# Reordering TensorE's work inside a slot of a fused attention and feed-forward layer: first half of the context directly behind the scores

## Chip, cores and metric

The kernel runs on 1 core of one Trainium2 chip. The metric is the device time of one execution in microseconds (us); the kernel before takes 118.5 us, the median of 3 runs (118.3 to 118.55).

## What is computed

One post-norm transformer layer in fp32. The input x is (8, 256, 128): 8 sequences of 256 tokens, width 128.

```
qkv    = x @ w_qkv.T + b_qkv                    # 16 heads of 8
scores = q @ k.T / sqrt(8), only |i - j| <= 8   # sliding window
ctx    = softmax(scores) @ v
x1     = layernorm(x + ctx @ w_out.T + b_out)
W1     = sum_k softmax(fc1_logits)[k] * A1[k] @ B1[k]     # 32 primitives of rank 64
W2     = sum_k softmax(fc2_logits)[k] * A2[k] @ B2[k]
out    = layernorm(x1 + gelu(x1 @ W1) @ W2)
```

## The kernel before

Each engine has its own instruction list, written out by hand; semaphores tie them together. The work on the 8 sequences is a pipeline of slots. TensorE's slot b (b = 0 to 6, the loop at L430) works on several sequences at once:

- `scores(b + 1)` (L324, L329): 4 matmuls that lay the mask into PSUM, then 32 small products on 32-row tiles of the array (64 records in the trace: each fp32 product leaves two).
- `project_out(b - 1)` (L357): context of sequence b-1 times w_out. It needs VectorE's turned context `cT` (L670).
- `compose(n)`: n chunks of the sum over primitives that makes W1 and W2. A plain chunk is one fp32 matmul of 512 columns (L388, two records). Of the chunks 14 to 31 every other pair is split into three fp32r matmuls (L380 to L382); these come in the last `compose(2)` of a slot.
- `attend(b, 0)` and `attend(b, 1)` (L346): the two halves of probabilities times values, 32 small products each (64 records) on 32-column tiles of the array. The first half waits for both turned halves of the probabilities (VectorE, L648), for the placed values `vx` (ScalarE, `place_v`, L525; semaphore `v_placed`) and for the normalised context of the sequence before (VectorE, L663).
- `turn_x1(b - 2)` (L367): turns the first layer norm's result into PSUM bank 4. It waits until q and k of sequence b+2 have been read from that bank, by `place_k` on ScalarE (L518).
- `values(b + 1)` (L313), and `project(b + 3)` (L302, L303): v, and q and k, of later sequences.

ScalarE's list is also fixed. Its part of slot b is `place_q` (L512), the exponentials of one half (L531), `place_k` (L518), `copy_x1T` (L547, which waits for `turn_x1`), the rounding of one chunk (L539, L540, L543), the exponentials of the other half, the rounding of a second chunk, in slot 2 alone the copy of W1 (L582), and `place_v(b + 1)` (L525), whose result TensorE's next slot needs:

```
if b >= 2:
    copy_x1T(b - 2)
...
if b >= 0:
    place_v(b + 1)
```

VectorE's part of slot b is: normalise and turn the context (L661, L663, L670), row maxima and shift of one half of the scores (L640, L642), `add_residual(b - 1)` (L679, waits for `project_out`), the other half of the scores, `split_x1T(b - 2)` (L693, waits for `copy_x1T`), `turn_v` (L656), and the two turns of the probabilities (L648).

After slot 6, TensorE runs the first feed-forward matmuls (L399 to L401), `attend(7, 0)` (waits for the normalised context of sequence 6), and the end phase.

Of the kernel before, what the change touches and what calls it, by code (L numbers as in the profile page):

```python
# [52 lines left out]
def block_kernel(nc, x, xt, w_qk_t, small, v_masks, late, weights, out):  # L53
# [4 lines left out]
    with ExitStack() as ctx:  # L58
# [3 lines left out]
        def sem(name):  # L62
            return ctx.enter_context(nc.semaphore(name))
# [110 lines left out]
        rowb_made = sem("rowb_made")  # L174
# [114 lines left out]
        def _(pe):  # L289
            done_chunks = [0]  # L290

            def project(b):
                if b == 0:
                    pe.wait_ge(wqk_loaded, 16)
                elif b >= 2:

                    pe.wait_ge(qk_placed, (NQ + 1) * (b if b > 2 else 1))
                pe.wait_ge(xT_loaded[b], 16)
                if b >= 5:
                    pe.wait_ge(x1T_split, b - 4)  # L300
                xb = xT[:, b, HALO:HALO + S]
                pe.matmul(q_ps(b), wqkT[:, 0, :], xb, start=True, stop=True).then_inc(qk_ready, 1)  # L302
                pe.matmul(k_ps(b), wqkT[:, 1, :], xb, start=True, stop=True).then_inc(qk_ready, 1)  # L303

            def values(b):
                if b == 0:
                    pe.wait_ge(v_masks_loaded, 16)
                    pe.wait_ge(xT_cleared, 2)
                if b >= 1:
                    pe.wait_ge(v_turned, b)  # L310
                if b >= 2:
                    pe.wait_ge(z_added, b - 1)
                pe.matmul(v_ps, wvT, xT[:, b, :], start=True, stop=True).then_inc(v_ready, 1)  # L313

            def scores(b):
                if b == 0:
                    pe.wait_ge(masks_made, 4)
                    pe.wait_ge(kx_cleared, 1)
                else:
                    pe.wait_ge(shifted, 2 * b)  # L320
                pe.wait_ge(qk_placed, (NQ + 1) * (b + 1))
                for j in range(NQ):
                    r = slice(QB * j, QB * (j + 1))
                    pe.matmul(s_ps[:, j, :], pick_bf[r, :], band_bf[r, :, :], start=True, stop=False,  # L324
                              skip_group_check=True)
                for m in range(BLOCKS):
                    for j in range(NQ):
                        r = slice(QB * j, QB * (j + 1))
                        mm = pe.matmul(s_ps[:, j, m * KW:(m + 1) * KW], qx[r, m, :, :], kx[r, m * QB:m * QB + KW],  # L329
                                       start=False, stop=(m == BLOCKS - 1), skip_group_check=True)  # L330
                        if m == BLOCKS - 1 and j % 2 == 1:
                            mm.then_inc(scored, 1)

            def attend(b, half):
                if half == 0:
                    pe.wait_ge(p_turned, 2 * (b + 1))
                    pe.wait_ge(v_placed, NQ * (b + 1))
                    if b == 0:
                        pe.wait_ge(vx_ones, 2 * NQ)
                    else:  # L340
                        pe.wait_ge(normalised, b)
                for m in range(half * BLOCKS // 2, (half + 1) * BLOCKS // 2):
                    for j in range(NQ):
                        o = cx_ps[QB * j:QB * (j + 1), m * NQ * (HD + 1):(m + 1) * NQ * (HD + 1)]
                        for w in range(2):
                            mm = pe.matmul(o, pT[:, b % 2, j, m, w, :], vx[:, b % 2, m + w, j, :, :],  # L346
                                           start=(w == 0), stop=(w == 1))
                if half == 1:
                    mm.then_inc(attended, 1)

            def project_out(b):
                if b > 0:
                    pe.wait_ge(z_added, b)
                pe.wait_ge(v_turned, min(b + 2, B))
                pe.wait_ge(cx_turned, b + 1)
                for t in range(TILES):
                    mm = pe.matmul(y_ps[:, t * D:(t + 1) * D], cT[:, t * GT:(t + 1) * GT, :],  # L357
                                   woutT[:, :], start=True, stop=True)
                mm.then_inc(y_ready, 1)

            def turn_x1(b):
                if b > 0:
                    pe.wait_ge(x1T_split, b)
                pe.wait_ge(qk_placed, (NQ + 1) * min(b + 5, B))
                pe.wait_ge(x1_made, b + 1)
                for t in range(TILES):
                    mm = pe.transpose(xt_ps[:, t * P:(t + 1) * P], x1[:, b * TILES + t, :], ident[:, :])  # L367
                mm.then_inc(x1_turned, 1)

            def compose(count):  # L370
                for c in range(done_chunks[0], done_chunks[0] + count):
                    start, stop = c % CH == 0, c % CH == CH - 1
                    if c == CH:
                        pe.wait_ge(w1_split, 1)
                    if c in split:
                        k = split.index(c)
                        n = k % HALVES
                        pe.wait_ge(wide_low, k + 1)
                        pe.wait_ge(narrow_low, k + 1)
                        pe.matmul(w_ps, narh[:, n, :], widh[:, n, :], start=start, stop=False, skip_group_check=True)  # L380
                        pe.matmul(w_ps, narh[:, n, :], widl[:, n, :], start=False, stop=False, skip_group_check=True)
                        mm = pe.matmul(w_ps, narl[:, n, :], widh[:, n, :], start=False, stop=stop,  # L382
                                       skip_group_check=True)
                    else:

                        i = c // PAIR
                        pe.wait_ge(nar_scaled, i + 1 - sum(p < i for p in SPLIT_PAIRS))
                        mm = pe.matmul(w_ps, parts[:, c % RING, 0:D], parts[:, c % RING, D:], start=start, stop=stop,  # L388
                                       skip_group_check=True)
                    mm.then_inc(chunk_done, 1)  # L390
                done_chunks[0] += count
# [37 lines left out]

            for b in range(B - 1):  # L430
                scores(b + 1)
                if b >= 1:
                    project_out(b - 1)
                else:
                    compose(1)
                    pe.wait_ge(rowb_made, 1)
                compose(1)
                attend(b, 0)
                compose(1)
                if b >= 2:  # L440
                    turn_x1(b - 2)
                values(b + 1)
                attend(b, 1)
                compose(2)
                if b + 3 < B:
                    project(b + 3)

            b = B - 1
# [481 lines left out]
```

## Time and profile before

| | |
|---|---|
| runs before, median (lowest to highest) | 118.5 us (118.3 to 118.55) |
| the profiled execution's own time | 116.87 us |
| its span, first to last instruction | 115.1 us |
| TensorE matmul busy | 107.0 us, 93% |
| VectorE busy | 87.9 us, 76% |
| ScalarE busy | 72.3 us, 63% |
| GpSimd busy | 56.3 us, 49% |
| mean granted TensorE clock | 0.998 of full speed |
| chain that ended last | TensorE 83%, VectorE 9%, issue 2%, ScalarE 2% |

An engine's busy time is that of its instructions, so a shift of one of its instructions against another engine does not show there. What matters here are start times inside a slot: the start of an instruction less the start of the one before on the same engine is what the earlier one costs the engine.

### The profile page before, as it was taken

To read this page: it belongs to the slowest core of one execution; us is meant where nothing else is said; L and a number is where in the kernel's file an instruction comes from. 1 tells how busy PE (TensorE), PEld (TensorE's weight loads), DVE (VectorE), ACT (ScalarE), POOL (GpSimd) and SP (SyncE) were. 2 spreads that over 40 slices of the span, in tenths; PEclk is the share of its full clock that TensorE was granted. 3 is DMA by queue.
4 is the path that set the end of the run, shared out by engine and by line. 5 is a ranking of instruction groups with operands and counts; after the bars stand their busy time and mean duration, and the time that the engine had idled before them with its cause. 6 is when DMAs were issued, how large, how long until landed. Compare 5 with 4: busy or idle time off the path is not lost.

```text
span 115.1 us, 4570 instructions
## 1 busy us (share of the span) xinstructions
PE 107.0 (93%) x1929; PEld 79.2 (69%) x1929; DVE 87.9 (76%) x207; ACT 72.3 (63%) x148; POOL 56.3 (49%) x91
## 2 busy tenths in 40 slices
PE   5959998999999999999999999899999999999930
PEld 2538584567659578568757757757778989898920
DVE  4157989685996999999899799999747376637391
ACT  4094929635996899979789789628963180705200
POOL 8213162242279359739919947940724612300960
PEclk9999999999999999999999999999999999999999
DMA  2899888689988888871000000000000000321033
GB/s 64 267 332 352 272 232 291 171 254 294 260 268 256 264 222 300 230 255 45 0 6 0 6 0 6 0 6 0 6 0 6 3 0 6 91 62 29 0 91 91
DMA packets 10675, 14.48 MB, mean 126 GB/s; under 512 B 1056, under 2 KB 6560, under 8 KB 10656
## 3 DMA queue, kind: packets, MB, share of 16 engines
q1 hardware_dynamic: 10368, 13.88, 39.9%
q8 instruction: 15, 0.25, 0.9%
q10 hardware_dynamic: 288, 0.33, 0.9%
q14 instruction: 4, 0.03, 0.1%
HBM read 13.15 MB, written 1.05 MB: 123 GB/s over the span
## 4 chain that ended last, share of the span: by engine, by line
PE 83%; DVE 9%; issue 2%; ACT 2%; POOLq 1%; POOL 0%; ACTq 0%
PE ps L388 16%; PE ps L329 10%; PE ps L346 10%; PE ps L406 9%; PE ps L357 4%; PE ps L417 3%; PE ps L302 3%; PE ps L399 3%; PE ps L400 3%; PE ps L401 3%; PE ps L303 3%; PE ps L313 3%; PE ps L380 2%; DVE pT L648 2%; PE ps L367 2%
## 5 line engine op out<-in xcount | busy, mean ns | idle before, releaser
L512 ACT ACTIVATE qx<-ps,bqm,small_sb 128x256 f32<-128x256 f32 x32 | 15.5, 563 | 11.8 <-PE ps L329 7.5
L388 PE MATMUL ps<-parts 128*128 128x512 f32 x44 | 22.7, 616 | 0.0
L807 POOL TENSOR_TENSOR widl<-parts,widh 128x512 fp32r<-128x512 f32 x10 | 12.8, 1285 | 13.8 <-ACT widh L539 13.8
L648 DVE STREAM_TRANSPOSE pT<-pr 128x1024 f32<-128x1024 f32 x16 | 19.3, 1210 | 0.0
L346 PEld LDWEIGHTS ps<-vx,pT 128*32 128x32 f32 x1024 | 12.2, 111 | 9.2 <-issue 9.2
L640 DVE TENSOR_REDUCE top<-ps 128x16 f32<-128x768 f32 x16 | 15.2, 947 | 4.1 <-PE ps L329 4.1
L642 DVE TENSOR_TENSOR pr<-ps,top 128x768 f32<-128x768 f32 x16 | 15.3, 957 | 0.6
L531 ACT ACTIVATE pr<-pr 128x768 f32<-128x768 f32 x16 | 13.5, 842 | 3.2 <-DVE pr L642 3.2
L525 ACT ACTIVATE vx<-v_sb 32x288 f32<-32x288 f32 x32 | 14.7, 460 | 1.2 <-DVE v_sb L656 0.6
L329 PEld LDWEIGHTS ps<-kx,qx 32*128 32x128 f32 x512 | 15.4, 187 | 0.0
L329 PE MATMUL ps<-kx,qx 32*128 32x48 f32 x512 | 15.1, 266 | 0.0
L554 ACT ACTIVATE hT<-ps 128x512 f32<-128x512 f32 x16 | 9.0, 599 | 9.4 <-PE ps L401 7.3
L346 PE MATMUL ps<-vx,pT 128*32 128x36 f32 x1024 | 14.2, 202 | 0.3 <-issue 0.3
L800 POOL TENSOR_TENSOR parts<-parts,wcol 128x256 f32<-128x256 f32 x11 | 6.7, 613 | 12.3 <-DMA parts<-in_weights 9.8
L857 POOL TENSOR_TENSOR rstd<-veps,halfc 128x4 f32<-128x4 f32 (+2 forms) x6 | 5.0, 835 | 13.0 <-DVE veps L697 13.0
L406 PE MATMUL ps<-w,hT 128*128 128x128 f32 x96 | 11.4, 275 | 0.0
L406 PEld LDWEIGHTS ps<-w,hT 128*128 128x128 f32 x96 | 11.1, 192 | 0.1
L388 PEld LDWEIGHTS ps<-parts 128*128 128x128 f32 x44 | 7.1, 189 | 2.9 <-issue 2.4
L547 ACT ACTIVATE x1h<-ps 128x256 fp32r<-128x256 f32 x8 | 3.1, 388 | 7.3 <-PE ps L367 7.3
L816 POOL TENSOR_TENSOR xr<-xr,row_bias 128x256 f32<-128x256 f32 x8 | 5.8, 731 | 3.5 <-DVE row_bias L742 3.5
L399 PE MATMUL ps<-x1h,w1h 128*128 128x512 f32 x16 | 6.7, 421 | 0.0
L401 PE MATMUL ps<-x1h,w1l 128*128 128x512 f32 x16 | 6.3, 395 | 0.0
(92 smaller groups left out, 182.7 us busy)
## 6 DMA issues: line engine op xcount, KB each, us to landing
parts<-in_weights SPq DMA_DIRECT2D x32, 320.0 KB, 4.3
xr<-in_x SPq DMA_DIRECT2D x8, 128.0 KB, 4.0
xT<-in_x_t SPq DMA_DIRECT2D x7, 128.0 KB, 4.1
out<-yo SPq DMA_DIRECT2D x3, 256.0 KB, 2.3
v_masks_sb<-in_v_masks SPq DMA_DIRECT2D x1, 200.0 KB, 3.5
late_sb<-in_late ACTq DMA_DIRECT2D x1, 192.0 KB, 3.5
xT<-in_x_t ACTq DMA_DIRECT2D x1, 128.0 KB, 3.3
wqkT<-in_w_qk_t SPq DMA_DIRECT2D x1, 128.0 KB, 3.1
```

The lines of the kernel that those rows point to most:

```text
L329: mm = pe.matmul(s_ps[:, j, m * KW:(m + 1) * KW], qx[r, m, :, :], kx[r, m * QB:m * QB + KW], start=False, stop=(m == BLOCKS - 1), skip_gro ...
L346: mm = pe.matmul(o, pT[:, b % 2, j, m, w, :], vx[:, b % 2, m + w, j, :, :], start=(w == 0), stop=(w == 1))
L388: mm = pe.matmul(w_ps, parts[:, c % RING, 0:D], parts[:, c % RING, D:], start=start, stop=stop, skip_group_check=True)
L399: pe.matmul(h_ps[i], w1h[:, f], x1h[:, tokens], start=True, stop=False)
L406: mm = pe.matmul(ff_ps[:, t * D:(t + 1) * D], hT[:, i, t * P:(t + 1) * P], w2[:, i, :], start=(i == 0 and t == 0), stop=(i == FI - 1), ski ...
L512: act.activation(qx[:, :, u, :], q_ps(b).rearrange("p (m q) -> p m q", q=QB), ACT.Identity, bias=bqm[:, u:u + 1], scale=qm[:, u:u + 1]).th ...
L525: act.activation(vx[r, b % 2, :, :, u, 0:HD], v_sb[r, :, :].rearrange("p m (j d) -> p m j d", j=NQ), ACT.Copy).then_inc(v_placed, 1)
L531: act.activation(p, p, ACT.Exp).then_inc(exp_done, 1)
L640: dve.tensor_reduce(t3, s4, AX.X, ALU.max).then_inc(max_found, 1)
L642: dve.tensor_tensor(pr[:, 2 * n:2 * n + 2, :, 0:KW], s4, t3.unsqueeze(3).broadcast_to([P, 2, BLOCKS, KW]), ALU.subtract).then_inc(shifted, 1)
L648: dve.transpose(pT[:, b % 2, 2 * n:2 * n + 2, :, :, :].rearrange("p c m w q -> p (c m w q)"), pr[:, 2 * n:2 * n + 2, :, :].rearrange("p c ...
L807: pool.tensor_tensor(widl[:, n, :], parts[:, c % RING, D:], widh[:, n, :], ALU.subtract).then_inc(wide_low, 1)
```

## The change

Only TensorE's list is written in another order, in the loop over slots; no instruction is added or removed, and the lists of ScalarE, VectorE, GpSimd and the DMA queues are untouched.

```diff
             for b in range(B - 1):
                 scores(b + 1)
+                if b == 0:
+                    compose(1)
+                    pe.wait_ge(rowb_made, 1)
+                attend(b, 0)
                 if b >= 1:
                     project_out(b - 1)
-                else:
-                    compose(1)
-                    pe.wait_ge(rowb_made, 1)
-                compose(1)
-                attend(b, 0)
-                compose(1)
+                compose(2)
+                values(b + 1)
                 if b >= 2:
                     turn_x1(b - 2)
-                values(b + 1)
                 attend(b, 1)
                 compose(2)
                 if b + 3 < B:
```

TensorE in a slot from 2 on (L329 scores, L346 a half of the context, L357 projected context, L388 a plain chunk, L313 values, L367 turn of x1), the first such slot:

```order
 L324 MATMUL ps<-band_bf,pick_bf 128x384 x4
 L329 MATMUL ps<-kx,qx 128x48 x32
+L346 MATMUL ps<-vx,pT 32x36 x32
 L357 MATMUL ps<-late_sb,cT 128x128 x2
-L388 MATMUL ps<-parts 128x512
-L346 MATMUL ps<-vx,pT 32x36 x32
-L388 MATMUL ps<-parts 128x512
+L388 MATMUL ps<-parts 128x512 x2
+L313 MATMUL ps<-xT,v_masks_sb 128x288
 L367 MATMUL ps<-late_sb,x 128x128 x2
-L313 MATMUL ps<-xT,v_masks_sb 128x288
 L346 MATMUL ps<-vx,pT 32x36 x32
```

The first half of the context moves ahead of the projected context and of one chunk; the two chunks then stand together, and the turn of x1 stands behind the values instead of ahead of them.

TensorE in slot 0, where there is neither a projected context nor a turn of x1:

```order
 L324 MATMUL ps<-band_bf,pick_bf 128x384 x4
 L329 MATMUL ps<-kx,qx 128x48 x32
+L388 MATMUL ps<-parts 128x512
+L346 MATMUL ps<-vx,pT 32x36 x32
 L388 MATMUL ps<-parts 128x512 x2
-L346 MATMUL ps<-vx,pT 32x36 x32
-L388 MATMUL ps<-parts 128x512
 L313 MATMUL ps<-xT,v_masks_sb 128x288
 L346 MATMUL ps<-vx,pT 32x36 x32
```

Here one chunk stays between the scores and the first half of the context, and one moves from before it to behind it.

## Rows read from the trace of the kernel before

**Rows 1.** Windows, slot 4: stretch, us, busy PE, PEld, DVE, ACT, POOL, clock, DMA, GB/s
```profile
53.39:62.86 9.47, 9.47 (x220) 6.77 (x220) 8.77 (x17) 8.18 (x19) 6.73 (x11) 1.00 0.01 4
```

**Rows 2.** Timeline, TensorE, slot 4 behind its scores: start us, length us, engine, line, operation, count
```profile
55.38 0.71 PE L357 MATMUL ps<-late_sb,cT 128*128 128x128 f32 x4
55.92 1.02 PE L388 MATMUL ps<-parts 128*128 128x512 f32 x2
56.88 0.87 PE L346 MATMUL ps<-vx,pT 128*32 128x36 f32 x64
57.68 1.12 PE L388 MATMUL ps<-parts 128*128 128x512 f32 x2
58.78 0.41 PE L367 MATMUL ps<-late_sb,x 128*128 128x128 f32 x2
59.03 0.65 PE L313 MATMUL ps<-xT,v_masks_sb 128*128 128x288 f32 x2
59.61 0.87 PE L346 MATMUL ps<-vx,pT 128*32 128x36 f32 x64
60.41 0.50 PE L380 MATMUL ps<-widh,narh 128*128 128x512 f32 x1
...
61.90 0.59 PE L302 MATMUL ps<-xT,wqkT 128*128 128x256 f32 x2
```

**Rows 3.** Chain that ended last: one plain chunk behind a projected context, slot 4
```profile
56.09 0.86 PE ps L388 x2
```

**Rows 4.** Timeline, ScalarE, slot 4
```profile
58.22 0.46 ACT L518 ACTIVATE kx<-ps,small_sb 128x256 f32<-128x256 f32 x1
59.23 0.38 ACT L547 ACTIVATE x1h<-ps 128x256 fp32r<-128x256 f32 x1 [0.55 <-PE ps L367]
...
62.56 1.90 ACT L525 ACTIVATE vx<-v_sb 32x288 f32<-32x288 f32 x4
```

**Rows 5.** Timeline, TensorE, slot 6 and the first half of the last context
```profile
74.04 0.68 PE L357 MATMUL ps<-late_sb,cT 128*128 128x128 f32 x4 [0.52 <-DVE cT L670]
...
76.31 1.12 PE L388 MATMUL ps<-parts 128*128 128x512 f32 x2
77.28 0.38 PE L367 MATMUL ps<-late_sb,x 128*128 128x128 f32 x2
77.49 0.65 PE L313 MATMUL ps<-xT,v_masks_sb 128*128 128x288 f32 x2
...
80.37 0.40 PE L399 MATMUL ps<-x1h,w1h 128*128 128x512 f32 x1
...
82.57 0.87 PE L346 MATMUL ps<-vx,pT 128*32 128x36 f32 x64
```

**Rows 6.** Timeline, VectorE, slots 4 to 6
```profile
57.36 0.41 DVE L679 TENSOR_TENSOR z<-ps,xr 128x256 f32<-128x256 f32 x1
...
60.06 0.41 DVE L693 TENSOR_TENSOR x1l<-ps,x1h 128x256 fp32r<-128x256 f32 x1
...
64.96 0.96 DVE L640 TENSOR_REDUCE top<-ps 128x16 f32<-128x768 f32 x1 [0.54 <-PE ps L329]
...
73.45 0.45 DVE L670 STREAM_TRANSPOSE cT<-cx 128x256 f32<-128x256 f32 x1
...
75.65 0.41 DVE L679 TENSOR_TENSOR z<-ps,xr 128x256 f32<-128x256 f32 x1
...
81.82 0.42 DVE L663 TENSOR_TENSOR cx<-ps,rden 128x256 f32<-128x256 f32 x1
```

**Rows 7.** Timeline, ScalarE, end of slot 1
```profile
33.75 1.92 ACT L525 ACTIVATE vx<-v_sb 32x288 f32<-32x288 f32 x4
```

**Rows 8.** Timeline, TensorE, start of slot 2
```profile
34.46 0.34 PE L324 MATMUL ps<-band_bf,pick_bf 32*128 32x384 bf16 x4
```

**Rows 9.** Timeline, ScalarE, slot 2: turned x1 copied
```profile
40.29 0.38 ACT L547 ACTIVATE x1h<-ps 128x256 fp32r<-128x256 f32 x1 [0.53 <-PE ps L367]
```

**Rows 10.** Timeline, ScalarE, values placed at the end of slot 2
```profile
44.10 1.91 ACT L525 ACTIVATE vx<-v_sb 32x288 f32<-32x288 f32 x4
```

## The prediction

> **What bounds the kernel now.** I read the windows view first: in slot 4 TensorE is busy 9.47 of 9.47 us, VectorE 8.77, ScalarE 8.18, with the clock at 1.00 (the 2.4 GHz level) [rows 1]. So TensorE's list sets the length of a slot (it starts at 53.39 with the scores, the next at 62.86), and the others follow closely. Then the timeline of TensorE [rows 2], where differences of starts price each piece, and that of ScalarE [rows 4], to see what it waits for and who waits for it. The reader should see three things there.
>
> First, TensorE pays for changing between small-tile work and full-array work. A plain chunk costs 0.86 us where its neighbours are of its own kind [rows 3]. Ahead of a half of the context it costs 56.88 - 55.92 = 0.96, and behind one 77.28 - 76.31 = 0.97 [rows 2, 5]. So going in costs some 0.10 and coming out some 0.11 us. In slot 4 the chunk behind the context costs 58.78 - 57.68 = 1.10: `place_k` ends only at 58.22 + 0.46 = 58.68 [rows 2, 4], and the turn of x1 starts 0.10 us later. TensorE thus loses some 0.13 us per slot to that wait, and 0.25 against 0.21 us for the turn itself.
>
> Second, ScalarE idles 0.55 us for the turn of x1 [rows 4] and from there on runs without a gap to the end of `place_v`: 62.56 + 1.90 - 59.23 = 5.23 us. Its end, 64.46, is not needed before the first half of the next context, which now comes 3.49 us into a slot (56.88 - 53.39), in slot 5 at 62.86 + 3.49 = 66.35.
>
> Third, VectorE waits 0.54 us per slot for the scores [rows 6]; in slot 6 it is late itself, and TensorE waits 0.52 us for `cT` [rows 5].
>
> **The change on TensorE alone.** From the start of the scores to what follows them are 1.99 us (55.38 - 53.39) [rows 1, 2]. New order, by starts: scores 1.99, first half of the context 0.80, projected context 0.55 (55.92 - 55.38, one change of kind included), two chunks 1.72, values 0.48 (59.61 - 59.03 less the 0.10), turn of x1 0.31 (0.21 + 0.10), second half 0.80, split chunks 1.49 (61.90 - 60.41), projection 0.96 (62.86 - 61.90). Sum 9.10 against 9.47 us. Of these 0.37, 0.20 is the pair of changes that goes (before, three returns to full-array work in a slot; now two), and 0.17 the wait on `place_k`, since the turn comes 5.54 us into the slot and `place_k` ended 5.29 us into it. The change from scores to context takes the place of the one from scores to full array; I take the same 1.99. Bounds: 0 to 0.1 more. In slot 0 a chunk still parts scores and context, so that nothing is gained. Slot 1 has no turn of x1: 0.20.
>
> The Trainium skill, page "TensorEngine Tiling (Array Packing)", section "Key Properties", says that changing the tiling mode drains the engine. The scores use row tiles and the context column tiles, so by that rule their meeting is a change as well. The trace agrees in so far as every change it holds costs about 0.1 us; had the two small kinds gone together freely, slots 1 and 2 would gain 0.1 us more each.
>
> **What the context now waits for.** It stands 1.99 us into the slot in place of 3.49, while the turn of x1 moves the other way, behind the values. ScalarE's list is not changed, so everything behind its copy of the turned x1 moves along. That closes a loop from the first half of one context to the next:
>
> - context to turn: 0.80 + 0.55 + 1.72 + 0.48 = 3.55
> - turn to copy: 0.41 (0.45 in slot 4, 59.23 - 58.78, where it came out of a wait)
> - copy to the end of `place_v`: 5.23 [rows 4]
> - from there to the context: 0.12, between the 0.10 for `place_k` above and the 0.14 from the end of `cT`, 73.90, to 74.04 [rows 5, 6]
>
> Sum 9.31 us: more than TensorE's 9.10, less than the 9.47 of now. Bounds 9.25 to 9.39. This is the term that I expect to decide.
>
> **Slot by slot** (starts now in brackets). Slot 2 begins at 34.26 (34.46) [rows 8]; `place_v` of slot 1 hangs on VectorE, not on a turn, and ends at 33.75 + 1.92 = 35.67 [rows 7], before the 36.25 at which the context is due: no wait. Turn at 39.80, copy at 40.21 (40.29) [rows 9]. From there to the end of `place_v` are 5.72 us in this slot, as the copy of W1 lies in it (44.10 + 1.91 - 40.29) [rows 9, 10]: end 45.93. TensorE is at the context of slot 3 at 34.26 + 9.10 + 1.99 = 45.35 and waits until 46.05: 0.70 us, more than slots 1 and 2 had gained (0.20 + 0.37). Then three rounds of 9.31: 55.36, 64.67, and 73.98 in slot 6. TensorE waits some 0.2 us at each in slots 4 and 5, and over 1 us in slot 6, which comes early since slot 5 has no projection. That wait takes the place of today's 0.52.
>
> **Other engines.** VectorE's `z` needs the projected context, now 0.80 later. In slot 4 that ends 1.99 + 0.80 + 0.71 = 3.50 us into the slot plus the wait of 0.2; `z` starts 57.36 - 53.39 = 3.97 into it [rows 6]: covered. `x1l` starts 60.06 - 53.39 = 6.67 into it and the copy ends near 5.54 + 0.41 + 0.38 + 0.2 = 6.53: covered by 0.14. In slot 6 the cover is gone: context at 73.98, projected context from 74.78 to 75.49, `z` at 75.55, although VectorE gets to that slot's scores 0.4 earlier (slot 5 begins at 55.36 + 9.10 - 1.99 = 62.47 in place of 62.86, and VectorE runs without a gap from there). So `z` gains only 0.10 on its 75.65, and VectorE, without a gap from there, brings `cx` of sequence 6 to 81.72 (81.82) [rows 6]. It ends at 82.14, and TensorE follows 0.12 later, if it is there. It is not: the second half in slot 6 is due at 77.83, the feed-forward at 80.12, its three groups take the 2.20 us of now, and `attend(7, 0)` starts at about 82.35 (82.57) [rows 5]. From here the order is as before, and the end moves by the same amount: -0.2 us. No GpSimd or DMA step moves: the first chunk of a slot is used about 1 us later, and rows 1 show a DMA share of 0.01 in slot 4, so no load is pressed by it there.
>
> The profiled execution took 116.87 us, so the sum gives 116.7. The shown runs have a median 1.6 us above; I carry the difference over: 118.5 - 0.2 = **118.3 us**.
>
> A rule that speaks against the change: the Trainium skill, "TensorE: Matmul & The Clock Gate", section "Architectural detail: the array is 16× 32×32, not 1× 128×128", says that ScalarE's queue is strictly first in, first out. So a late turn of x1 delays even work that does not need it. The trace agrees: ScalarE stood idle 0.55 us at the copy [rows 4].
>
> **Rivals.**
>
> *A: ScalarE does not hold the context back.* Then slots 2 to 4 cost TensorE 9.10 and the gains stand: 0.20 in slot 1, 0.37 in each of slots 2 to 4, in all 1.3 us by slot 5, and VectorE, which has 0.54 of slack per slot, carries them to the end: 117.2 us. For it: ScalarE is busy only 8.18 of 9.47. Against: the gapless 5.23 us.
>
> *B: each round is longer than I add up, and the kernel gets slower.* The place is the context of slot 6. `z` there follows it by 1.57 us, and VectorE's list from `z` to the last context has no slack. If the context comes at 74.2 in place of 73.98, the end is where it is now; from 74.4 on it is over 0.2% late. That takes 0.1 us more in each of four steps (slot 2 and three rounds), and the bounds of my terms hold 0.08. With 0.15 in each, context at 74.58, the time is 118.9 us. For it: a context that starts out of a wait, and a turn whose weights come right behind other full-array work, are not in the trace in this form. Against: TensorE's wait in slots 4 and 5 hides errors of its own pieces ahead of the context.
>
> *C: the waits on ScalarE are there but the rounds are shorter,* 9.15 to 9.2: up to 0.5 us more gain, 117.9 us. A release faster than 0.10, or chunks that hide the coming-out cost, would do it.
>
> *D: nothing moves,* because the change does not do what it says. The lists exclude that: TensorE's differs in all seven slots.
>
> **Numbers.** Forecast 118.3 with 0.5; A 0.1; B 0.2; C 0.2. A measurement can tell about 0.2% (0.24 us) from no change. The forecast's own spread, 118.0 to 118.6, straddles that bound: 0.18 of it counts as faster, 0.30 as same, 0.02 as slower. A gives 0.10 and C 0.17 to faster, B gives 0.16 to slower, and 0.03 of C and 0.04 of B fall within the bound: faster 0.45, same 0.37, slower 0.18. The range 117.6 to 118.9 leaves out A and the worst of B.
>
> **What the profile would show.** If right: `attend(b, 0)` of slots 3 to 6 released by ScalarE's `vx`, with TensorE idle some 0.7, 0.2, 0.2 and 1.1 us; starts of that context 9.3 us apart; the PEld wait on `kx` ahead of the turn gone; no wait at all in slots 1 and 2. The largest doubt is the length of a round: wrong if the contexts of slots 3 to 6 are under 9.2 or over 9.4 us apart, or if something other than `vx` releases them.

## Result and profile after

The changed kernel is **slower**: 118.03 us against 117.07 us (medians of 20 runs each, interleaved; the 3 runs that were shown before lay high in that spread). Ratios here and below leave out runs more than 1.5% above the fastest of their kernel; so taken, the ratio is 1.007, 95% interval 1.004 to 1.010. The forecast was 118.3 with a fall of 0.2 us, and the range in us was drawn about 118.5; against the kernel before as now measured, 0.7% is a rise of 0.8 us. That 118.03 lies near 118.3 is luck: the forecast started from three high runs, and the change went the other way. A second measurement of the same kernel gave 1.002 (0.997 to 1.007), so I estimate the loss at about half a per cent.

The profiled execution took 117.96 us with a span of 116.1 (before 116.87 and 115.1). TensorE was busy 106.0 us where it had been 107.0: it does the same matmuls and stands idle for longer. Its timeline, slot 0, slot 2, and the first halves of the context in slots 3 to 6 (start us, length us, engine, line, operation, count, and the idle time before it with what ended it):

```profile
14.88 0.34 PE L324 MATMUL ps<-band_bf,pick_bf 32*128 32x384 bf16 x4
...
17.92 0.73 PE L346 MATMUL ps<-vx,pT 128*32 128x36 f32 x50
19.46 0.35 PE L346 MATMUL ps<-vx,pT 128*32 128x36 f32 x14 [0.80 <-issue]
...
25.72 0.34 PE L324 MATMUL ps<-band_bf,pick_bf 32*128 32x384 bf16 x4
...
34.93 0.34 PE L324 MATMUL ps<-band_bf,pick_bf 32*128 32x384 bf16 x4
...
40.78 0.80 PE L346 MATMUL ps<-vx,pT 128*32 128x36 f32 x57
42.29 0.33 PE L346 MATMUL ps<-vx,pT 128*32 128x36 f32 x7 [0.71 <-issue]
...
45.00 0.34 PE L324 MATMUL ps<-band_bf,pick_bf 32*128 32x384 bf16 x4
46.99 0.87 PE L346 MATMUL ps<-vx,pT 128*32 128x36 f32 x64
...
56.29 0.85 PE L346 MATMUL ps<-vx,pT 128*32 128x36 f32 x64
...
65.58 0.85 PE L346 MATMUL ps<-vx,pT 128*32 128x36 f32 x64
...
74.87 0.88 PE L346 MATMUL ps<-vx,pT 128*32 128x36 f32 x64 [1.00 <-ACT vx L524]
```

Two things stand in these rows. The contexts of slots 3 to 6 are 9.30, 9.29 and 9.29 us apart, and the last waits 1.00 us for `vx`. And twice TensorE stops **in the middle** of a half of the context, after record 50 in slot 0 and after record 57 in slot 2, and goes on with `issue`: the profile shows no semaphore that released it. Nothing stands between one record and the next there but the next instruction. The kernel before has one such gap, of 0.32 us, inside the first half of slot 0 (after record 48), and the prediction gives it no price:

```profile
18.59 0.73 PE L346 MATMUL ps<-vx,pT 128*32 128x36 f32 x48
19.65 0.36 PE L346 MATMUL ps<-vx,pT 128*32 128x36 f32 x16 [0.32 <-issue]
```

Taken by slot starts, before and after: slot 0 10.37 and 10.84 us, slot 1 9.40 and 9.21, slot 2 9.46 and 10.07, slot 3 9.47 and 9.12, slot 4 9.47 and 9.26, slot 5 8.60 and 8.43, slot 6 8.91 and 9.22. Slots 1, 3, 4 and 5 are shorter; slots 0, 2 and 6 lose more than that. Some 0.2 us more is lost at the start, and 0.4 in the two halves of the last context.

VectorE and ScalarE around slot 6 after the change:

```profile
76.43 0.42 DVE L678 TENSOR_TENSOR z<-ps,xr 128x256 f32<-128x256 f32 x1 [0.17 <-PE ps L357]
```
```profile
63.58 1.91 ACT L524 ACTIVATE vx<-v_sb 32x288 f32<-32x288 f32 x4
...
69.53 0.38 ACT L546 ACTIVATE x1h<-ps 128x256 fp32r<-128x256 f32 x1 [0.86 <-PE ps L367]
...
72.86 1.91 ACT L524 ACTIVATE vx<-v_sb 32x288 f32<-32x288 f32 x4
```

`place_v` ends at 63.58 + 1.91 = 65.49, and the context starts at 65.58; 72.86 + 1.91 = 74.77, and it starts at 74.87.

### The profile page after: what moved, and what is told of

The parts are those of the page before. It is cut to its first block, busy times and chain, and to the rows that moved or that the text cites. A ratio compares the mean times of both kernels' runs of the same rounds, so it can differ in the third digit from the quotient of the medians.

```text
span 116.1 us, 4570 instructions
## 1 busy us (share of the span) xinstructions
PE 106.0 (91%) x1929; PEld 81.0 (70%) x1929; DVE 88.2 (76%) x207; ACT 72.4 (62%) x148; POOL 56.3 (48%) x91
## 4 chain that ended last, share of the span: by engine, by line
PE 85%; ACT 6%; issue 3%; DVE 2%; POOLq 1%; POOL 0%; ACTq 0%
PE ps L388 17%; PE ps L346 11%; PE ps L329 10%; PE ps L406 9%; PE ps L357 4%; PE ps L417 3%; PE ps L302 3%; PE ps L399 3%; PE ps L401 3%; PE ps L400 3%; PE ps L313 3%; PE ps L303 3%; PE ps L380 2%; PE ps L324 2%; ACT qx L511 2%
## 5 line engine op out<-in xcount | busy, mean ns | idle before, releaser
L388 PE MATMUL ps<-parts 128*128 128x512 f32 x44 | 21.1, 602 | 0.0
L346 PEld LDWEIGHTS ps<-vx,pT 128*32 128x32 f32 x1024 | 12.5, 111 | 6.9 <-issue 6.7
L346 PE MATMUL ps<-vx,pT 128*32 128x36 f32 x1024 | 14.6, 202 | 2.9 <-issue 1.5
L329 PEld LDWEIGHTS ps<-kx,qx 32*128 32x128 f32 x512 | 15.4, 187 | 0.0
L329 PE MATMUL ps<-kx,qx 32*128 32x48 f32 x512 | 15.1, 266 | 0.0
L799 POOL TENSOR_TENSOR parts<-parts,wcol 128x256 f32<-128x256 f32 x11 | 6.7, 613 | 13.2 <-DMA parts<-in_weights 10.6
L388 PEld LDWEIGHTS ps<-parts 128*128 128x128 f32 x44 | 7.6, 190 | 5.5 <-issue 5.0
L406 PE MATMUL ps<-w,hT 128*128 128x128 f32 x96 | 11.4, 275 | 0.0
L406 PEld LDWEIGHTS ps<-w,hT 128*128 128x128 f32 x96 | 11.1, 192 | 0.1
```

The source lines that it names most:

```text
L406: mm = pe.matmul(ff_ps[:, t * D:(t + 1) * D], hT[:, i, t * P:(t + 1) * P], w2[:, i, :], start=(i == 0 and t == 0), stop=(i == FI - 1), ski ...
```

## Experiments

**Theory F (instruction supply).** The theory says that TensorE's instructions are fetched in blocks while the kernel runs, and that a block sometimes comes late. The page of the profile has one row for such transfers:

```profile
q8 instruction: 15, 0.25, 0.9%
```

15 packets with 0.25 MB together are 16 KB each. TensorE has 1929 matmuls and as many weight loads in the page, so a packet comes to some 257 of its instructions (an estimate, 3858 / 15; no other engine has more than 207). The scores and the halves of the context are 64 short records each, with as many weight loads: half a context is 128 instructions in 0.80 us, a plain chunk is 4 in 0.86 us. By the theory, when a chunk is taken from between them, the end of a block is reached earlier, and the next block isn't there yet. The Trainium skill, "Runtime: NRT & Kernel Launch", section "Instruction fetch mechanics", says that an engine's instruction memory is refilled in 16 KiB blocks of 256 instructions by a DMA queue that the engine's sequencer drives, and calls the cost of a block border mostly hidden. The packets agree with the size; the cost is not hidden here. **Rivals:** N, the gaps are chance; O, the new order of slot 0 costs by itself, through another engine; R, the loss sits in the rounds over ScalarE. Theory L is the prediction's round of 9.3 us over ScalarE.

**Both kernels again, and both with light loads.** The light kernels load 2 of 128 rows of each weight chunk from 16 on, so W2 comes from what the buffers already hold and is another matrix; the DMA share in 36 to 44 us is 0.05 in e3 and 0.09 in e4, where the changed kernel has 0.82.

```diff
-                sp.dma_start(parts[:, c % RING, :], weights_v[:, c, :]).then_inc(...)
+                p = slice(0, P if c < RING else 2)
+                sp.dma_start(parts[p, c % RING, :], weights_v[p, c, :]).then_inc(...)
```

> The changed kernel once more, unaltered. Theory F (instruction supply): TensorE's stalls inside attend(0, 0) and attend(2, 1), marked issue in the trace, are its instructions arriving late; they come back at the same two places, 0.8 and 0.7 us within 0.3 us. Rival N (noise): they are chance; they move to other places or go, and the time is then 1 us lower in the profiled run.

> The kernel before once more, unaltered. Ratio 1.000 within 0.003 by any theory. Theory F: one stall, inside attend(0, 0), 0.3 us. Rival N: stalls of up to 0.8 us at other places.

> The changed kernel, where each of the weight chunks 16 to 31 loads 2 of its 128 rows alone (the rest of the ring keeps what chunks 0 to 15 left, so W2 is another matrix). Theory F with contention: instructions share the DMA engines with the weights, so the stall of slot 2 (at 41 us) goes, that of slot 0 stays: about 0.7 us less than the changed kernel. Theory F without contention (the fetch is late by its position in the list, whatever else the DMA carries): both stalls stay, no difference. Rival N: no pattern.

> The kernel before, with the same light chunks 16 to 31. Every theory: no stall of slot 2 to lose, so the time is that of before within 0.3%. If e3 is below this one by 0.2 us or more, the change gains what the sum said once the stalls are away.

Measured: e1 1.002 (0.997 to 1.007), e2 0.998 (0.993 to 1.003), e3 1.004 (0.999 to 1.008), e4 1.003 (0.999 to 1.007). As times these tell little apart, and the 0.7 us that e3 was to save isn't there. The timelines do. Slot 0 of e1, then of e2:

```profile
17.86 0.73 PE L346 MATMUL ps<-vx,pT 128*32 128x36 f32 x50
20.21 0.35 PE L346 MATMUL ps<-vx,pT 128*32 128x36 f32 x14 [1.62 <-issue]
```
```profile
18.74 0.87 PE L346 MATMUL ps<-vx,pT 128*32 128x36 f32 x64
```

In the changed order (after, e1, e3) the gap is at record 50 all three times, with 0.80, 1.62 and 1.08 us, and slot 0 takes 10.8, 11.7 and 11.1 us. In the old order (before, e2, e4) it is 0.32, none and none, with 10.4, 9.8 and 9.8 us; e16 below, with the same slot 0, has 0.59 at record 48 and 10.6 us. So the place is fixed and the size varies with the execution: my 0.8 within 0.3 was too narrow. The gap in slot 2 of the changed kernel was 0.71 us in its first profile, about 0.16 in e1 (the half context took 1.03 in place of 0.87) and none in e3; the old order had 0.24 there in e2 (1.11), and none in its first profile and in e4. When the block's transfer began can be read from the DMA view in slices of 0.1 us, here the changed kernel at 39.8 and e3 at 37.1:

```profile
q8 instruction: 1, 0.02, 59.6%
```
```profile
q8 instruction: 1, 0.02, 62.8%
```

59.6% of 16 engines over 0.1 us is 0.95 us: the block was underway from 39.8 to 40.8, and TensorE went on at 42.29. In both kernels the first half context of slot 2 had started at 36.9 and 36.7. With the weights loading the transfer began 2.9 us after that, without them 0.4 us. That the weights' transfers delay it is not shown, though. From the start of slot 2 to this transfer are 4.9 us in the changed kernel and 4.1 in e1, but 3.5 in e5 and 2.7 in e10 (below), which have the same order up to there and all weights, against 2.5 in e3. In the old order it is 3.3 us in e4 and, with all weights, 3.2 (e14) to 4.5 (e2). And the gap of slot 2 had almost gone in e1 as well. What sets the moment of the transfer stays open. What the gaps share is their end: in all eleven of 0.3 us and more inside a run of equal records, in slots 0 to 3 of eight profiles here and below, TensorE goes on 1.3 to 1.5 us after the end of such a transfer (here 40.8 and 42.29).

**The two parts apart.** e5 changes slots 1 to 6 alone. Against the changed kernel:

```diff
                 if b == 0:
                     compose(1)
                     pe.wait_ge(rowb_made, 1)
-                attend(b, 0)
-                if b >= 1:
+                    compose(1)
+                    attend(b, 0)
+                    compose(1)
+                else:
+                    attend(b, 0)
                     project_out(b - 1)
-                compose(2)
+                    compose(2)
                 values(b + 1)
```

e6, and e14 again, change slot 0 alone. Against the kernel before:

```diff
                 if b >= 1:
                     project_out(b - 1)
+                    compose(1)
                 else:
                     compose(1)
                     pe.wait_ge(rowb_made, 1)
-                compose(1)
                 attend(b, 0)
-                compose(1)
+                compose(1 if b else 2)
```

> The changed order in slots 1 to 6 alone, slot 0 as before. Theory F: the stall inside attend(0, 0) goes back to 0 to 0.35 us, slot 0 takes 9.8 to 10.4 us and not 10.8 to 11.7. That is 0.5 to 1.5 us less than the changed kernel; against the kernel before it keeps the gain of the sum, 0.2 us, less a stall in slot 2: ratio 0.997 to 1.002. Rival R (the loss sits in the rounds over ScalarE): as slow as the changed kernel, ratio 1.003 to 1.007.

> The kernel before, with slot 0 alone in the new order (one chunk moved from before the first half of the context to behind it). Theory F: the stall inside attend(0, 0) is 0.8 to 1.6 us, slot 0 takes 10.8 to 11.7 us, and the time is above that of before by 0.5 to 1.0 us, ratio 1.004 to 1.009. Rival R: no difference, ratio within 0.002.

> e6 once more, for a profile whose start is undisturbed. Theory F: stall of 0.8 to 1.6 us inside attend(0, 0) at record 50, slot 0 of 10.8 to 11.7 us, ratio 1.006 to 1.016. Rival N: slot 0 of 10.0 us or less, ratio within 0.003.

Measured: e5 **1.001** (0.996 to 1.005), e6 **1.011** (1.006 to 1.017), e14 **1.011** (1.007 to 1.015). Slot 0 alone costs what the whole change costs, or more. R loses its ground, since slots 1 to 6 alone aren't measurably slower; e5's interval still reaches 0.5%. e6's profile was disturbed at its start (slot 0 began at 16.63 in place of 14.9, with the granted clock at 0.78 in 8 to 12 us) and shows only 0.21 us of gap. e14's is clean, and has it at record 50:

```profile
17.48 0.73 PE L346 MATMUL ps<-vx,pT 128*32 128x36 f32 x50
19.02 0.35 PE L346 MATMUL ps<-vx,pT 128*32 128x36 f32 x14 [0.81 <-issue]
```

Over all profiles with the warm-up as it was, slot 0 takes 9.81 to 10.64 us in the old order (8 profiles, mean 10.02) and 10.03 to 11.67 in the new one (5 profiles, mean 10.90). The means are 0.88 us apart, about the chunk of 0.86 us that was moved away.

**The same order, more instructions ahead.** The 9 warm-up matmuls of 512 columns become 36 of 128. That puts 54 more instructions ahead of everything and costs nothing: the warm-up's rows read 4.02 us either way.

```diff
-            for n in range(WARM):
-                pe.matmul(ps[:, 0, :], warm_in[:, 0:P], warm_in[:, :], start=True, stop=True)
+            for n in range(4 * WARM):
+                pe.matmul(ps[:, 0, 0:P], warm_in[:, 0:P], warm_in[:, 0:P], start=True, stop=True)
```

> The changed kernel, its 9 warm-up matmuls of 512 columns written as 36 of 128: the same columns, 54 more weight loads and matmuls in TensorE's list ahead of everything, so that the blocks in which its instructions are fetched end 54 instructions earlier in the work. Theory F: the stall leaves record 50 of attend(0, 0); slot 0 takes 9.8 to 10.0 us, as the block that was short of time now begins some 2 us earlier. The time is 0.5 to 1.5 us below the changed kernel unless a later block takes its place (named by its stall). Rival N (chance): stalls stay where they were.

> The kernel before with the same 36 short warm-up matmuls. Theory F: it has little stall to lose, so the ratio is 0.997 to 1.003; it is the control of e7, for the warm-up's own time.

> The kernel before with slot 0 in the new order (as e6) and the 36 short warm-up matmuls (as e7, e8), so that no block of instructions ends inside attend(0, 0). Theory F: slot 0 takes 9.8 to 9.9 us, no stall there, and the ratio is 0.997 to 1.003, where e6 had 1.011. Rival O (the new order of slot 0 costs by itself, through another engine): still 1.006 to 1.015.

Measured: e7 1.000 (0.996 to 1.004), e8 1.000 (0.997 to 1.002), e13 **1.001** (0.998 to 1.005). e13 has e14's order, and e14's 1.1% is gone. Its slot 0 takes 24.71 - 14.89 = 9.82 us against 25.29 - 14.44 = 10.85 in e14:

```profile
14.89 0.34 PE L324 MATMUL ps<-band_bf,pick_bf 32*128 32x384 bf16 x4
17.93 0.87 PE L346 MATMUL ps<-vx,pT 128*32 128x36 f32 x64
21.13 0.87 PE L346 MATMUL ps<-vx,pT 128*32 128x36 f32 x64
24.71 0.34 PE L324 MATMUL ps<-band_bf,pick_bf 32*128 32x384 bf16 x4
```

So the order of slot 0 costs nothing by itself, and O falls. The block came much sooner: its transfer began at 11.4 us in e13 and at 16.6 in e14, here in this order.

```profile
q8 instruction: 1, 0.02, 60.4%
```
```profile
q8 instruction: 1, 0.02, 57.2%
```

The end of the block has not left the context, as e13's expectation had it: 54 instructions are 27 records with their weight loads, so it now stands behind record 23 of the same half. The next block was simply there in time. Slot 0 takes 9.82 us in all five kernels with the short warm-up matmuls, in either order. In e7 the gaps come back elsewhere: 0.94 us inside the projected context of slot 1, ahead of its last record, and 0.62 before the last record of a half context in slot 3.

**Shorter rounds.** e9 is e5 with `place_v` ahead of the second chunk's rounding on ScalarE (the copy of W1 ahead of both); e12 is e7 with that edit. e10 is e5 with the turn of x1 ahead of the values.

```diff
-                for k in halves[1:]:
-                    round_chunk(k)
                 if b == 2:
...
                 if b >= 0:
                     place_v(b + 1)
+                for k in halves[1:]:
+                    round_chunk(k)
```

```diff
-                values(b + 1)
                 if b >= 2:
                     turn_x1(b - 2)
+                values(b + 1)
```

> Slots 1 to 6 in the changed order, slot 0 as before, and on ScalarE place_v stands ahead of the second chunk's rounding (the copy of W1 ahead of both). Theory L (a round over ScalarE of 9.3 us holds the context): the wait of the context for vx in slots 3 to 5 goes, the contexts of slots 2 to 5 are 9.10 apart and that of slot 6 comes at its place behind the scores; profiled span 0.5 to 1 us below e5's without its slow stretch, stalls aside. Rival F alone (instruction supply is all that costs): contexts stay 9.29 apart.

> The changed kernel with the 36 short warm-up matmuls of e7 and the early place_v of e9. Theory F: block ends stand as in e7, so the stalls come at the same records as in e7 (first half of the context of slot 1 region, end of the second half in slot 3), 0.5 to 1 us each; theory L: no wait for vx in slots 4 and 5. If the stalls are elsewhere, F is wrong.

> Slots 1 to 6 in the changed order but with the turn of x1 ahead of the values as before, slot 0 as before. Theory L: the round is shorter by the values, 0.48, so 8.8 us, and TensorE's own 9.1 to 9.25 sets the slots; the wait for vx stays in slots 3 and 6 alone, shorter by 0.5. Rival: rounds of 9.3.

Measured: e9 **1.024** (1.019 to 1.029), e12 **1.027** (1.022 to 1.033), e10 0.999 (0.994 to 1.003). e9 is a miss of mine: the wait for `vx` does go, but the second rounding comes 1.9 us later, GpSimd's list has it ahead of the layer norm, and so TensorE waits for VectorE, which waits for GpSimd, which waits for ScalarE. e9 in slot 4:

```profile
56.14 0.46 POOL L812 TENSOR_TENSOR narl<-narw,narh 128x128 fp32r<-128x128 f32 x1
...
57.51 0.62 POOL L829 TENSOR_TENSOR x<-z,mv 128x256 f32<-128x256 f32 x1
58.26 0.42 DVE L681 TENSOR_TENSOR z<-ps,xr 128x256 f32<-128x256 f32 x1 [0.80 <-POOL x L829]
...
58.83 0.74 PE L313 MATMUL ps<-xT,v_masks_sb 128*128 128x288 f32 x2 [0.33 <-DVE z L681]
```

e12 shares that loss, and settles something else. In the changed kernel the block ended behind record 57 of slot 2's second half context; with 54 more instructions ahead it ends behind record 30, 27 records and as many weight loads earlier:

```profile
40.75 0.49 PE L346 MATMUL ps<-vx,pT 128*32 128x36 f32 x30
41.87 0.51 PE L346 MATMUL ps<-vx,pT 128*32 128x36 f32 x34 [0.63 <-issue]
```

That was expected in slots 1 and 3, as in e7, and F was to be wrong if the stalls were elsewhere; one came in slot 1 (1.23 us, at e7's place), the other in slot 2. What speaks for F all the same is the position in TensorE's list. Counting its weight loads, matmuls and semaphore instructions in each trace, the gap of slot 0 stands at 449 in either order (record 48 or 50: the moved chunk is four instructions), that of slot 1 in e7 and e12 at 961, that of slot 2 at 1474 in the changed kernel and in e12, that of slot 3 in e7 at 1985. They are 511 to 513 apart, twice the 257 of a packet, with the 54 instructions ahead or without. So the places that can stall are fixed by the count, and which of them do varies with the execution. Why only every second border shows a gap was not looked into.

In e10 the contexts of slots 4 and 5 start 1.99 us behind their slot with no wait for `vx`, and that of slot 6 waits 0.50 in place of 1.00: L holds. But its slots 2 to 4 take 9.46 or 9.47 us and not 9.1 to 9.25, since the turn, ahead of the values, waits for `place_k` again (0.18 us idle at 60.01 and at 69.48).

**The part that gained, alone.** e11 and e16 are the kernel before with one edit, the turn of x1 behind the values; e15 adds the short warm-up matmuls.

```diff
+                values(b + 1)
                 if b >= 2:
                     turn_x1(b - 2)
-                values(b + 1)
```

> The kernel before with one edit: the turn of x1 behind the values. By the sum, the wait on place_k (0.13 to 0.17 us in each of slots 2 to 5) goes and nothing dense is built: slots 2 to 4 take 9.30 us in place of 9.45 to 9.48, no new stall, ratio 0.994 to 0.998. Rival: ScalarE's later copy gives it back, ratio 1.000 to 1.003.

> e11 once more: slots 2 to 4 of 9.30 us, ratio 0.993 to 0.998.

> The kernel before with the turn of x1 behind the values (as e11) and the 36 short warm-up matmuls. Ratio 0.993 to 0.998: slots 2 to 4 of 9.30 us and no stall in slot 0.

Measured: e11 0.996 (0.991 to 1.001), e16 0.999 (0.996 to 1.002), e15 0.997 (0.993 to 1.001). Slots 2 to 4 take 9.30 or 9.31 us in all three, as expected. e15's profile has the shortest span of all, 113.7 us (115.5 us for that execution), with no gap inside a context. e16 kept the slot 0 of the kernel before and its gap, 0.59 us. As a time, none of the three is clear of no change; a fall of 0.3% fits all of them. No version clearly beats the kernel before.

## Why the prediction was wrong

- **The failed step is slot 0**: "In slot 0 a chunk still parts scores and context, so that nothing is gained." Nothing is gained, but something is lost. One chunk of 0.86 us left the stretch between the scores and the end of the first half context. TensorE reached the end of its block of instructions that much earlier, and stood until the next was there. Measured on its own: +1.1% (e6, e14), 0.88 us in the mean of slot 0, and nothing once the block's transfer begins 5 us sooner (e13). The gap of 0.71 us in slot 2 is of the same kind, and the prediction has no term for it either; it came in one of the three profiles of this order with that size. I had priced TensorE's list by its matmuls, its semaphores and its changes of kind, and not by how fast it uses up instructions.
- **No rival had it.** B, the one on the slow side, put the loss in the context of slot 6. That context did come at 74.87, later than B's bound of 74.4, but not because the rounds were long: it was 0.9 late already in slot 3 (46.99 for 46.05), from the later start and the gaps in slots 0 and 2. With slot 0 as before (e5) the four contexts come at 46.08, 55.37, 64.66 and 73.94, for 46.05, 55.36, 64.67 and 73.98 in the prediction.
- **TensorE's own sum held.** Scores to context 1.99, and the slot without wait 9.10 (slot 2 of e5, 34.31 to 43.41; 9.12 in slot 3 of the changed kernel). The saved change of kind gave 0.20 (slot 1: 9.21 for 9.40). The wait on `place_k` went.
- **The round over ScalarE held**: 9.29 for 9.31. The profile names `vx` as what released the context in slot 6 alone; in the others `place_v` ended 0.09 us before it (65.49 and 65.58 above; 45.99 and 46.08 in e5). The wait in slot 3, expected at 0.7, was 0.62 in e5; in the changed kernel the gap in slot 2 had used it up, which is why slot 2 lost 0.6 and slot 3 gained 0.35.
- **Slot 6 held**: the wait of 1.0 for `vx`, and `z` released by the projected context (76.43, 0.17 us late), so that VectorE hands the delay on to the last context and the end phase.
- **The sign.** With the gain of 0.2 us in slots 1 to 6 not to be told from nothing (e5: 1.001, interval 0.996 to 1.005) and slot 0's 0.5 to 1.9 us on top, the whole comes out slower. I gave slower 0.18 and counted nothing of it to this cause.

## What to carry to other kernels

A list of many short matmuls has a price that isn't in any row of busy time: how soon the next block of instructions is needed. Ahead of such an edit look for gaps of kind `issue` that start in the middle of a run of equal instructions; where there is one, however small, a long instruction in front of it is its cover. Moving that away cost here about the cover's length (0.88 for 0.86 us in the mean). A few harmless instructions more at the start of the list tell such a stall from one that belongs to the work: it keeps its count from the start of the list (1474 in both cases above), so it moves in the work by as many, or goes.

Of the two edits in slots 2 to 4, the swap of two full-array pieces gave its 0.16 us per slot by itself (9.30 for 9.46 in e11), though no time is clear of no change. The earlier context would have given 0.2 us more, but the round of 9.29 us over ScalarE took that back from slot 3 on.

## What had not been expected

- A block of instructions was underway 0.9 to 2.0 us, and TensorE went on only 1.3 to 1.5 us after it had arrived (slot 0 of e1: from 16.8 for 2.0 us, on at 20.21; of e14: from 16.6 for 0.9 us, on at 19.02).
- A wait of 1 us can be followed by a lower clock. In e5, TensorE waited 1.00 us for `vx` in slot 6, and the granted clock was down in the stretch behind it, so that two chunks took 2.73 us in place of 1.88. The windows view (stretch, us, busy PE, PEld, DVE, ACT, POOL, clock, DMA, GB/s):

```profile
62.48:70.88 8.40, 8.28 (x215) 6.29 (x214) 7.86 (x14) 7.32 (x17) 6.01 (x10) 1.00 0.02 4
73.90:77.50 3.60, 3.56 (x70) 2.66 (x71) 2.67 (x6) 0.84 (x1) 2.08 (x4) 0.55 0.03 5
79.30:81.60 2.30, 2.30 (x71) 1.99 (x71) 1.75 (x3) 1.99 (x4) 0.00 (x0) 1.00 0.00 0
```

  A clock of 0.55 is close to the 1.2 GHz level all through. In e11 the clock was 0.65 in 74 to 78 us, around a wait of 0.69 us for `cT` in slot 6, and that kernel lacks the new place of the context. The profiles of the changed kernel, of e1 and of e7 have the wait of 1.0 us and kept their clock, so it happens in some executions only, and that the wait is its cause is not shown. How much of the changed kernel's wider spread (116.5 to 119.8 us) it makes up was not measured.
